# New instruction orders, PSUM banks, dummy matmuls and a moved rounding step in a fused attention and expert layer

### Which function is being tuned?

```python
xn = layernorm(x)
# attention branch
q, k, v = split(einsum('btd,ed->bte', rms_norm(xn), w_qkv), 3)
q, k = rms_norm(q), rms_norm(k)
w = cumsum(exp(k), 1); kv = cumsum(exp(k) * v, 1)
y = sigmoid(q) * kv / (w + 1e-06)
u, g = split(einsum('bte,fe->btf', y, w_swiglu), 2)
attn = xn + einsum('btd,ed->bte', u * silu(g), w_out)
# expert branch, per sequence of 512 tokens
probs = softmax(xn @ w_router); top-2 experts; slot = place in the expert's queue, under 64
expert_in = einsum('gth,gtec->gech', xn, dispatch)
h = gelu(einsum('gech,ehf->gecf', expert_in, wi))
ffn = einsum('gech,gtec->gth', einsum('gecf,efh->gech', h, wo), probs * dispatch)
out = xn + attn + ffn
```

### What does the change do?

VectorE's statistics are taken per sequence, with a semaphore step for each. ScalarE instead of GpSimd rounds `wi`. `keep_clock` puts sixteen dummy matmuls (512 columns each, results never read) at six places in TensorE's first round. The loads of the first round, and the order on every engine in every round, are new; GpSimd now has one order for all rounds, in which both `rms` steps of a pair stand ahead of the first `weigh_v`. Banks are assigned anew, and the bank waits of `route`, `project`, `positions`, `turn_w`, `turn_kv`, `turn_eq`, `swiglu`, `dispatch`, `gates`, `expert_up`, `expert_down` and `attention_out` follow the new owners (left out below). VectorE's reciprocal is unchanged.

```diff
         WT_B = (1, 2, 5, 6, 7, 4)
-        LOGITS_B, POS_B, GATE_B = 3, 3, 3
-        PROJ_B = ((0, 4, 0, 4), (0, 4, 0, 4))
-        TW_B, TKV_B, TQ_B = (1, 1), (2, 2), (0, 0)
-        U_B, V_B = (1, 1), (2, 2)
-        EIN_B = ((7, 4), (5, 6))
-        HID_B = (5, 6, 5, 6, 5, 6, 5, 6)
-        EO_B = (7, 7, 7, 7)
-        ACC_B = (5, 6)
+        LOGITS_B, POS_B, GATE_B = 7, 0, 0
+        PROJ_B = ((1, 0, 2, 4), (4, 6, 7, 1))
+        TW_B, TKV_B, TQ_B = (0, 7), (1, 4), (6, 1)
+        U_B, V_B = (7, 0), (2, 1)
+        EIN_B = ((3, 2), (4, 5))
+        HID_B = (2, 5, 3, 6, 2, 5, 6, 3)
+        EO_B = (3, 4, 5, 3)
+        WARM_B, WARM_N = (2, 5, 5, 3, 2, 2), (3, 3, 3, 3, 2, 2)
+        ACC_B = (2, 6)
         x_in = sems("x_in", G)
...
@@ -257,11 +258,11 @@
                 sp.dma_start(out_pairs[n, g], out_sb[g][:]).then_inc(stored[g], 16)
             def first_round():
+                load_x(0, 0)
                 load_x(0, 1)
-                load_x(0, 0)
-                load_w_gate()
                 load_w_in()
                 load_wi()
+                load_w_gate()
                 transpose_x(0, 0)
                 transpose_x(0, 1)
                 load_wo()
@@ -273,9 +274,9 @@
                 load_x(a, 0)
                 transpose_x(a, 0)
                 transpose_x(a, 1)
-                store(b, 0)
                 transpose_D(a)
                 store(b, 1)
+                store(b, 0)
...
             HALVES = ((0, 0), (1, 0), (0, 1))
+            def keep_clock(i):
+                if i == 0:
+                    pe.wait_ge(const_ready, 4)
+                if i == 1:
+                    pe.wait_ge(wT_copied, 3)
+                    pe.wait_ge(wT_rest_ready, 3)
+                if i == 4:
+                    pe.wait_ge(qkv_read[0], nth(0, J, 2))
+                for _ in range(WARM_N[i]):
+                    pe.matmul(bank[WARM_B[i]][:].rearrange("p (a b) -> p a b", a=4), ones16[:],
+                              ones16[:].unsqueeze(1).to_broadcast([P, 4, P]), start=True, stop=True)
...
@@ -540,88 +562,94 @@
                 mm.then_inc(comb_done[g], 1)
             def first_round():
+                keep_clock(0)
                 turn_w_in()
+                keep_clock(1)
                 turn_w_gate()
+                keep_clock(2)
                 project(0, 0, 0)
                 project(0, 0, 1)
                 route(0)
+                project(0, 1, 0)
                 project(0, 0, 2)
-                project(0, 0, 3)
-                project(0, 1, 0)
                 project(0, 1, 1)
                 project(0, 1, 2)
+                project(0, 0, 3)
+                project(0, 1, 3)
+                keep_clock(3)
                 positions(0)
-                project(0, 1, 3)
+                keep_clock(4)
+                keep_clock(5)
...
             def middle_round(a):
                 b = a - 1
+                dispatch(b, 0, 0)
                 turn_w(b, 0)
                 turn_eq(b, 0)
                 dispatch(b, 1, 0)
                 turn_kv(b, 0)
+                dispatch(b, 0, 1)
                 dispatch(b, 1, 1)
-                dispatch(b, 0, 0)
-                dispatch(b, 0, 1)
                 gates(b)
                 turn_w(b, 1)
+                expert_up(b, 0)
                 turn_kv(b, 1)
-                expert_up(b, 0)
                 expert_up(b, 1)
                 expert_up(b, 2)
+                expert_up(b, 3)
+                turn_eq(b, 1)
+                expert_up(b, 4)
                 expert_down(b, 0)
-                expert_up(b, 3)
-                expert_up(b, 4)
-                turn_eq(b, 1)
                 expert_up(b, 5)
                 expert_down(b, 1)
-                swiglu(b, 0)
                 expert_up(b, 6)
                 expert_down(b, 2)
+                expert_up(b, 7)
+                swiglu(b, 0)
+                expert_down(b, 3)
                 project(a, 0, 0)
-                expert_up(b, 7)
                 project(a, 0, 1)
                 project(a, 0, 2)
                 route(a)
-                attention_out(b, 0)
-                project(a, 0, 3)
                 project(a, 1, 0)
                 swiglu(b, 1)
                 project(a, 1, 1)
-                expert_down(b, 3)
+                attention_out(b, 0)
+                project(a, 0, 3)
                 project(a, 1, 2)
                 project(a, 1, 3)
+                attention_out(b, 1)
                 positions(a)
-                attention_out(b, 1)
                 combine(b, 0)
                 combine(b, 1)
...
@@ -647,6 +675,10 @@
                 for i, part in enumerate((w_gate[:, 0, 0:H], w_gate[:, 0, H:2 * H], w_back[:])):
                     act.wait_ge(wT_done, 4 + i)
                     nc.scalar.activation(part, bank[WT_B[3 + i]][:, 0:P], ACT.Copy).then_inc(wT_copied, 1)
+
+            def round_wi(e):
+                act.wait_ge(wi_in, 16)
+                nc.scalar.activation(wi_hi[:, e], wi_sb[:, e], ACT.Copy).then_inc(wi_hi_ready, 1)
...
@@ -703,59 +735,67 @@
             def first_round():
                 copy_w_in()
+                round_wi(0)
+                round_wi(1)
+                round_wi(2)
+                round_wi(3)
                 copy_w_gate()
+                round_wi(4)
+                round_wi(5)
                 copy_qkv(0, 0, 0)
+                round_wi(6)
                 copy_qkv(0, 0, 1)
+                copy_qkv(0, 1, 0)
+                round_wi(7)
                 copy_qkv(0, 0, 2)
+                copy_qkv(0, 1, 1)
+                copy_qkv(0, 0, 3)
+                copy_qkv(0, 1, 2)
                 exp_logits(0)
-                copy_qkv(0, 0, 3)
-                copy_qkv(0, 1, 0)
-                copy_qkv(0, 1, 1)
-                copy_qkv(0, 1, 2)
+                copy_qkv(0, 1, 3)
                 exp_qk(0, 0)
-                copy_qkv(0, 1, 3)
                 exp_qk(0, 1)
...
@@ -1007,25 +1046,26 @@
                                         ALU.add).then_inc(out_ready[g], 1)
             def first_round():
-                statistics(0)
+                statistics(0, 0)
+                statistics(0, 1)
                 mean_var(0)
                 normalise_x(0, 0)
                 normalise_x(0, 1)
                 rest_w_in()
                 rest_wi(0)
+                rest_wi(1)
+                rest_wi(2)
                 rest_w_gate()
-                rest_wi(1)
+                rest_wi(3)
+                rest_wi(4)
                 copy_logits(0)
+                rest_wi(5)
                 choose_first(0)
                 choose_second(0)
-                rest_wi(2)
-                softmax(0)
-                rest_wi(3)
-                rest_wi(4)
                 count(0)
                 slots(0)
-                rest_wi(5)
                 place(0)
+                softmax(0)
                 rest_wi(6)
                 rest_wi(7)
...
@@ -1037,66 +1077,67 @@
                 invert(b, 0)
                 copy_gates(b)
                 mix(b, 0)
+                sum_kv(b, 1)
                 y_high(b, 0)
+                statistics(a, 1)
+                statistics(a, 0)
+                mean_var(a)
                 sum_w(b, 1)
+                eo_high(b, 0)
                 y_low(b, 0)
-                statistics(a)
-                mean_var(a)
-                eo_high(b, 0)
-                sum_kv(b, 1)
+                normalise_x(a, 0)
+                denominator(b, 1)
                 eo_low(b, 0)
-                normalise_x(a, 0)
                 normalise_x(a, 1)
+                invert(b, 1)
+                gate_v(b, 0)
                 eo_high(b, 1)
-                denominator(b, 1)
+                mix(b, 1)
+                gate_u(b, 0)
+                y_high(b, 1)
                 eo_low(b, 1)
-                gate_v(b, 0)
-                invert(b, 1)
+                y_low(b, 1)
+                copy_logits(a)
                 eo_high(b, 2)
-                gate_u(b, 0)
-                mix(b, 1)
-                y_high(b, 1)
-                copy_logits(a)
-                y_low(b, 1)
                 choose_first(a)
-                eo_low(b, 2)
                 choose_second(a)
                 gate_v(b, 1)
+                eo_high(b, 3)
                 gate_u(b, 1)
-                eo_high(b, 3)
+                eo_low(b, 2)
                 eo_low(b, 3)
                 count(a)
                 slots(a)
                 place(a)
+                softmax(a)
                 finish(b, 0)
-                softmax(a)
                 finish(b, 1)
...
@@ -1136,10 +1177,6 @@
             assert steps[0] == CONST_STEPS
             pool.wait_ge(const_ready, CONST_STEPS)
             pool.wait_ge(ones_ready, 2)
-
-            def round_wi(e):
-                pool.wait_ge(wi_in, 16)
-                nc.gpsimd.tensor_scalar(wi_hi[:, e], wi_sb[:, e], 0.0, 1.0, ALU.add, ALU.mult).then_inc(wi_hi_ready, 1)
...
@@ -1247,55 +1284,27 @@
```

(138 more changed lines are left out.)

90 lines of the change are left out of this document (37 added, 53 removed).

### What does the profiler show before the change?

How to read it: one execution, slowest core, us unless ns; L and a number is a source line. 1 busy time by engine, 2 the same in 40 slices (tenths; PEclk the granted TensorE clock), 3 DMA queues, 4 the chain that set the end, 5 groups by cost and what they waited for, 6 DMA issues and landing times.

```text
span 175.3 us, 4874 instructions
## 1 busy us (share of the span) xinstructions
PE 143.0 (82%) x1758; PEld 110.1 (63%) x1758; DVE 148.3 (85%) x324; ACT 97.5 (56%) x331; POOL 88.3 (50%) x134
## 2 busy tenths in 40 slices
PE   0303961998989999997889999996889999999991
PEld 0201321658857689686666696895656886888781
DVE  1583868899999999998999999999998899999541
ACT  2301887096425995974039995941287959642200
POOL 4389579980698348402892745208954393000000
PEclk9999996599999999999999999999999999999999
DMA  5876870922023002970060009910360039100003
GB/s 144 267 276 121 263 219 2 214 65 84 4 49 70 4 4 72 216 198 0 4 120 0 4 0 199 240 48 0 77 50 0 4 94 218 52 4 0 0 4 120
DMA packets 36471, 15.38 MB, mean 88 GB/s; under 512 B 25440, under 2 KB 34400, under 8 KB 36448
## 3 DMA queue, kind: packets, MB, share of 16 engines
q1 hardware_dynamic: 36448, 15.08, 36.4%
HBM read 6.69 MB, written 2.10 MB: 50 GB/s over the span
## 4 chain that ended last, share of the span: by engine, by line
POOL 34%; issue 34%; PE 14%; DVE 11%; ACT 2%; DMA 2%; POOLq 1%; DVEq 0%; SPq 0%; ACTq 0%
DVE xn L821 7%; POOL rqk L1207 7%; POOL kv L1213 6%; POOL res L1195 5%; POOL rstd L1154 4%; PE bank L492 3%; PE bank L513 3%; POOL rms_xn L1176 3%; PE bank L537 2%; DMA xs<-in_L_attn_x_dram 2%; POOL wi_hi L1142 2%; PE bank L422 1%; PE bank L528 1%; POOL before L1238 1%; PE bank L349 1%
## 5 line engine op out<-in xcount | busy, mean ns | idle before, releaser
L513 PE MATMUL bank<-wo_sb,hid 128*64 128x128 f32 x512 | 31.5, 275 | 6.2 <-DVE eo_lo L996 6.2
L513 PEld LDWEIGHTS bank<-wo_sb,hid 128*64 128x64 f32 x512 | 27.8, 137 | 9.0 <-ACT hid L701 4.5
L349 PE MATMUL bank<-w_in,xnT 128*128 128x384 f16 x96 | 22.9, 368 | 9.0 <-issue 7.9
L701 ACT ACTIVATE hid<-bank 128x512 f32<-128x512 f32 x32 | 18.8, 602 | 17.9 <-PE bank L492 17.4
L661 ACT ACTIVATE sq<-bank 128x128 f32<-128x128 f32 x64 | 17.3, 284 | 19.2 <-PE bank L349 18.9
L938 DVE RECIPROCAL rden<-den 128x512 f32<-128x512 f32 x8 | 26.7, 3337 | 0.0
L679 ACT ACTIVATE eqw<-qkv,rqk 128x128 f32<-128x128 f32 x64 | 19.6, 388 | 12.0 <-POOL rqk L1207 12.0
L492 PE MATMUL bank<-ein_hi,wi_hi 128*128 128x128 f16 x128 | 22.8, 220 | 1.2 <-ACT hid L701 1.0
L492 PE MATMUL bank<-ein_lo,wi_hi 128*128 128x128 f16 x128 | 22.7, 219 | 0.0
L492 PE MATMUL bank<-ein_hi,wi_lo 128*128 128x128 f16 x128 | 22.7, 219 | 0.0
L349 PEld LDWEIGHTS bank<-w_in,xnT 128*128 128x128 f16 x96 | 8.7, 104 | 18.5 <-issue 15.2
(11 more groups left out here) (108 smaller groups left out, 342.9 us busy)
## 6 DMA issues: line engine op xcount, KB each, us to landing
xs<-in_L_attn_x_dram SPq DMA_DIRECT2D x8, 256.0 KB, 3.3
wi_sb<-in_L_ffn_wi_dram SPq DMA_DIRECT2D x1, 2048.0 KB, 10.0
out_dram<-out_sb SPq DMA_DIRECT2D x8, 256.0 KB, 2.3
wq_rows<-in_L_attn_w_qkv_dram SPq DMA_DIRECT2D x1, 192.0 KB, 3.4
ws_rows<-in_L_attn_w_swiglu_dram SPq DMA_DIRECT2D x1, 128.0 KB, 3.1
xnT<-xh SPq DMA_TRANSPOSE x8, 3.0
wo_rows<-in_L_attn_w_out_dram SPq DMA_DIRECT2D x1, 64.0 KB, 3.4
DT<-D SPq DMA_TRANSPOSE x4, 7.8
```

Of the source, the lines that this page charges most:

```text
L349: mm = pe.matmul(bank[PROJ_B[g][j]][:, 0:QKV], xnT[g][:, x_half, j * P:(j + 1) * P], w_in[:, w_half], start=(i == 0), stop=(i == 2))
L513: mm = pe.matmul(bank[EO_B[ep]][a * C:(a + 1) * C, g * H:(g + 1) * H], hid[(2 * ep + a) % 4][:, k, g, :], wo_sb[:, 2 * ep + a, k, :], star ...
L701: nc.scalar.activation(hid[e % 4][:].rearrange("p k g c -> p (k g c)"), bank[HID_B[e]][:], ACT.Gelu_apprx_tanh).then_inc(hid_ready, 1)
```

### How fast was the old version?

| what | value |
|---|---|
| median of three runs | 178.64 us |
| profiled execution, time / span | 177.02 us / 175.3 us |
| VectorE (DVE) busy | 148.3 us, 85% |
| TensorE (PE) busy | 143.0 us, 82% |
| ScalarE (ACT) busy | 97.5 us, 56% |
| GpSimd (POOL) busy | 88.3 us, 50% |
| mean granted TensorE clock | 0.978 |

### Did it help?

New time over old: 0.9558, so faster.

The kernel took 170.33 us (median of 4 runs, 169.59 to 171.12) against 178.28 us for the kernel before (4 runs): ratio 0.9558, 95% interval 0.9495 to 0.962, about 8 us faster. The profiled execution took 169.76 us with a span of 168.0 us, so 7.3 us less span than before.

The account below looks back on a forecast made before the run. The prediction took VectorE to bound the middle rounds, GpSimd to hold up the first and TensorE to bound the last; 0.7 + 1.3 + 2.3 = 4.3 us made 178.64 into 174.3 us, range 171 to 179.

Parts of the forecast that it names:

- First round, forecast 1.3 us: First round: moving wi's roundings off GpSimd starts the exponentials earlier, and dummies may lift TensorE's clock; 1.3 us off the end.
- 4.2 us on ScalarE: First round: eight wi roundings cost ScalarE about 0.53 us each, together 4.2 us, part while waiting for the first projection.
- Middle rounds, forecast 0.7 us and at most 2.6: Middle rounds: VectorE bounds, its work stays; orders and banks win at most its idle time, 2.6 us; 0.7 us counted.
- Last round, forecast 2.3 us: Last round: TensorE bounds; both rqk ahead of kv on GpSimd take kv's 2.02 us and some wait off the chain.
- The forecast way to slower: ScalarE's roundings delay projections and exponentials; bank waits cost about 1 us per middle round: 183.7 us; slower by over 1%: 0.15.

### Why was the prediction wrong: the gain was 8 us, not 4.3?

**Direction: right.** Faster by over 1% was forecast and measured (170.33 against 178.28 us). The size, 174.3 us with a range of 171 to 179, was wrong in all three terms of its sum: the first round gave 3.9 us and not 1.3, the middle rounds 2.8 us and not 0.7, the last round 0.5 us and not 2.3. The third error hid part of the other two.

**First round, forecast 1.3 us: mis-sized, and the largest miss; 3.9 us were measured up to the first expert matmul (39.44 to 35.52 us).** The mechanism was right: GpSimd's roundings of `wi` stood ahead of the steps that the exponentials wait for. With the eight roundings put back on GpSimd the changed kernel's first expert matmul came at 40.10 us, later than before the change, and the kernel took 173.37 us. So that move accounts for all that the first round gained, and for 3.0 us of the time by the medians (3.7 us by the ratios). The forecast set 4.2 us on ScalarE against it; in fact six of the eight fell between 12.16 us and 15.88 us, before ScalarE's first projection, for which it then still waited 0.86 us. The dummy matmuls did not matter here: without them the first expert matmul came at 35.80 us and the kernel took 170.84 us.

**Middle rounds, forecast 0.7 us and at most 2.6: the step that failed.** It said that VectorE, busy 19.49 of 20 us, bounds them, that the change takes none of its work away, and that new orders and banks can therefore win at most its idle time, 0.5 us in 20. The three middle stretches became 2.84 us shorter, and neither half of the step holds. First, those 20 us were fuller than the rest: over the three stretches VectorE was idle for 6.15 of 109.35 us. Second, it was not this idle time that was won: 5.84 us of it were left. VectorE's busy time fell by 2.53 us for the same instructions. Their own durations add up to 1.1 us less and they overlap by 1.5 us more. Of the 1.1 us, 0.9 is `normalise_x`, which met GpSimd's rounding of xn in each round before the change (0.64 us for one write of 128x128 instead of 0.34) and no longer does.

In TensorE's account its idle time in these stretches fell from 8.57 to 4.91 us. It had waited 6.2 us there for VectorE to read the one bank of expert_down, and none of that wait is left. VectorE for its part waited 2.2 us for TensorE before and 2.9 us after. That VectorE's busy time doesn't set the length was shown by a reordering of VectorE alone: with three groups of dependent instructions side by side again it was busy 1.0 us less in the three stretches, they became 0.2 us shorter, and the kernel took 169.15 us. How much of the 2.84 us is owed to TensorE's shorter waits, and how much to VectorE's shorter busy time, the runs do not part.

**Last round, forecast 2.3 us for the second rqk ahead of the first kv: nothing like it was there to win.** The chain of waits was read as if TensorE waited for rqk. But from the last D at 138.78 us to the first expert matmul at 148.79 TensorE was busy 9.88 of 10.01 us. It was working off combine, dispatch and transposes:
```profile
138.78:148.79 10.01, 9.88 (x131) 7.80 (x130) 9.47 (x10) 7.95 (x31) 5.68 (x6) 1.00 0.64 132
```
After the change the same stretch was 8.76 us and all busy. One attention_out (1.1 us) now stands ahead of positions, which D waits for, and so combine had begun 0.86 us before D, where before it began 0.09 us after. First the row before, then the one after (their D started at 138.78 and 133.27 us):
```profile
138.87 0.22 PE L537 MATMUL bank<-eo_hi,DT 128*128 128x128 f16 x1
```
```profile
132.41 0.22 PE L559 MATMUL bank<-eo_hi,DT 128*128 128x128 f16 x1
```
The stretch from the first expert matmul to the last matmul is 22.46 against 22.99 us. So the step was wrong for the kernel before. In the new set of orders rqk ahead of kv is needed all the same: with kv put back between the two, the kernel took 176.28 us at its fastest.

**The main cause.** The largest single part, 3.0 to 3.7 of the 8 us, is the roundings' move from GpSimd to ScalarE, shown by putting them back (173.37 us). The rest, some 4 to 5 us, comes from the first expert matmul on, where TensorE waits less and VectorE is busy for less time, and it belongs to no single order: a second bank for expert_down given to the kernel before won 0.9 us, the wait going over to the next pair's projection (7.4 us for the transposed x); the first two expert_down stages put into one bank of the changed kernel cost 22.1 us (192.42 us); VectorE's old order in the middle rounds cost 12.1 us (182.45 us), GpSimd's old order 19.2 us (189.57 us). The reading that fits them is that the banks let TensorE run ahead, and the other orders bring x, `kvsum`, `s` and the counts in time for it. That each of the three is needed beside the others is shown; that these alone would make the gain, without the new orders of ScalarE, of TensorE and of the loads, was not tried.

**The forecast way to slower** (ScalarE's roundings delay the projections, new bank waits hold TensorE about 1 us a round, 183.7 us) did not happen, but its second half was no idle fear: three mismatches of orders or banks, those of 182.45, 189.57 and 192.42 us, made the kernel slower than it was before the change.

### What carries over to other kernels?

Where two engines are both over 90% busy and share banks, take neither busy share as a bound: busy time itself can change with what runs beside it, as VectorE's fell by 2.53 us here. List what each waits for, and ask what it will meet next when that wait is taken away. Before a step on the chain of waits is priced, look whether the engine at its end was idle at all: here TensorE was busy 9.88 of 10.01 us. Orders and banks of an in-order kernel are one set: judge them together, since undoing one part can cost more than the whole set brought (12 to 22 us in three cases here, for a gain of 8).

### What did the runs show of the hardware?

GpSimd's rounding of 128x512 took 0.62 us alone, and 2.45 us when it began (27.48 us) while VectorE wrote D (27.16 to 29.45 us); after the change a GpSimd add of 128x8 took 0.74 to 0.92 us beside D and 0.20 us otherwise. By the Trainium skill's page "SBUF — State Buffer", section "SBUF: two separate sides", a GpSimd instruction that reads SBUF and a VectorE instruction with two SBUF inputs take a shared pair of ports as an exclusive lock for a whole instruction; that rounding ended 0.5 us after D did, which agrees.

It goes the other way too: with GpSimd's old order VectorE's product y of 128x512 took 2.35 us and not 0.68 when it began 0.54 us after a GpSimd add of 2.35 us. Such waiting is counted as busy time of the engine that waits.

The dummy matmuls did not keep the clock up: in about the first 36 us TensorE had half clock (1.2 GHz) for 6.8 us in the kernel before, in the changed kernel and in the changed kernel without them; it was in one stretch before, in two after, in one again without them. Where TensorE waited longer in the middle rounds, its clock was lower there too: 1.00 in the second middle stretch of the changed kernel, with 2.12 us idle, and 0.92 with the first two expert_down stages in one bank, with 5.13 us idle, where its busy time for the same work rose from 33.98 to 35.87 us. So that stretch became longer by more than the 3.0 us of added waiting.
